# Routing steps dealt out over the mixing slots in PSUM, with GpSimd's products moved and two kinds of spread repeated

## What was changed

The routing, before in two blocks of dependent steps on VectorE, is cut into eleven parts of one or two steps, one part in each of slots 7 to 17. The logits are computed from the centred input at slot 3, and the reciprocal root is multiplied in afterwards, once into the logits and once into the gates; the normalised copy of the input and its broadcast are dropped, and the experts scale the centred input by the gate times the root. The routing's working tiles now lie in PSUM, in bank 1. The experts stand in slots 19 to 26 in a row. GpSimd begins its products when three row sums are done, and the third row sum moves from norm slot 1 to norm slot 0; the first two row sums come after the back part's work in their slots. TensorE repeats the same spread: twice for mixing slots below 18 and for the first window, three times for the next six windows. The queries already lay in PSUM for VectorE's products, in another bank.

```diff
@@ slots
-        LOGIT, ROUTE1, ROUTE2, G_TURN = 8, 10, 12, 13
-        XG = [15, 17, 19, 21, 23, 24, 25, 26]
+        LOGIT, G_COPY, G_TURN = 3, 17, 18
+        ROUTE_SLOTS = range(7, 18)
+        XG = [19, 20, 21, 22, 23, 24, 25, 26]
@@ tiles
+        psL, psM, psH, psG, psI = [ps[:, 1, 32 * k:32 * k + 32].rearrange("p (t e) -> p t e", e=EXPERTS) for k in range(5)]
@@ GpSimd
                 if front:
+                    if main:
+                        pl.wait_ge(S["vsum_step"], 5 * i + 3)
                     products(m, range(len(BY_POOL)))
                 if back:
-                    pl.wait_ge(S["lnA_bc"], j + 1)
+                    pl.wait_ge(S["gs_ready"], j + 1)
                     power("lnB", rs[:], var[:], j)
@@ TensorE
-                if s == slots[4]:
+                if s == slots[4] and tag != "lnA":
...
-            def r_spread(i, n):
+            def r_spread(i, n, times):
...
+                for _ in range(times):
+                    m = pe.matmul(psW, spread[0:gr, n % KW, :], rT[:, n // KW, :], start=True, stop=True)
+                m.then_inc(S["r_spread"], 1)
...
+            def e_spread(o, times):
+
+                for _ in range(times):
+                    m = pe.matmul(psE[:, o % 4, :], spread[0:ge, o % NB, :], eT[:, o // NB, :], start=True, stop=True)
+                m.then_inc(S["e_spread"], 1)
...
-                            e_spread(o + AHEAD)
+                            e_spread(o + AHEAD, 2 if o < G_TURN else 1)
...
-                                r_spread(i, 0)
+                                r_spread(i, 0, 2)
                             if n + 1 < WINS:
-                                r_spread(i, n + 1)
+                                r_spread(i, n + 1, 3 if n < 6 else 1)
...
                 if s == LOGIT:
-                    pe.wait_ge(S["lnA_xn"], i + 1)
+                    pe.wait_ge(S["lnA_cent"], i + 1)
+                    pe.wait_ge(S["wx_ready"], i)
                     for t in range(TILES):
-                        m = pe.matmul(psA[:, 1, EXPERTS * t:EXPERTS * (t + 1)], xn[:, P * t:P * t + P], rw[:], start=True, stop=True)
+                        m = pe.matmul(psL[:, t, :], xc[:, P * t:P * t + P], rw[:], start=True, stop=True)
@@ ScalarE
+                if s == G_COPY:
+                    ac.wait_ge(S["gs_ready"], i + 1)
+                    ac.wait_ge(S["g_turned"], i)
+                    ac.activation(gate[:], psG, ACT.Copy).then_inc(S["g_ready"], 1)
@@ VectorE: parts 0, 3 and 10 of the eleven
+                if part == 0:
                     ve.wait_ge(S["logit_mm"], i + 1)
+                    ve.wait_ge(S["lnA_rs"], i + 1)
+                    ve.tensor_tensor(psL, psL, per_tile(rs[:]), ALU.mult).then_inc(S["route_step"], 1)
...
+                if part == 3:
+                    ve.wait_ge(S["route_step"], k + 4)
+                    ve.scalar_tensor_tensor(out=psM, in0=psL, scalar=0.0, in1=rank[:], op0=ALU.is_equal, op1=ALU.mult)\
+                        .then_inc(S["route_step"], 1)
+                    ve.wait_ge(S["route_step"], k + 5)
+                    ve.tensor_reduce(top[:, 1, :], psM, AX.X, ALU.min).then_inc(S["route_step"], 1)
...
+                if part == 10:
+                    ve.wait_ge(S["route_step"], k + 17)
+                    ve.tensor_tensor(psG, psH, hot[:], ALU.add).then_inc(S["gates"], 1)
+                    ve.wait_ge(S["gates"], i + 1)
+                    ve.tensor_tensor(gate_rs[:], psG, per_tile(rs[:]), ALU.mult).then_inc(S["gs_ready"], 1)
...
-                if s == ROUTE1:
-                    route(i, 0)
-                if s == ROUTE2:
-                    route(i, 1)
+                if s in ROUTE_SLOTS:
+                    route(i, ROUTE_SLOTS.index(s))
...
-                    ve.tensor_tensor(xg[:, e % 2, :], xn[:], psA[:, 0, :], ALU.mult).then_inc(S["xg_ready"], 1)
+                    ve.tensor_tensor(xg[:, e % 2, :], xc[:], psA[:, 0, :], ALU.mult).then_inc(S["xg_ready"], 1)
...
-                    if main and VERT <= s < VERT + 2:
-                        row_sums(i, s - VERT)
...
-                        if main and n in (1, 4, 5):
-                            row_sums(i, (1, 4, 5).index(n) + 2)
+                        if main and n in (0, 4, 5):
+                            row_sums(i, (0, 4, 5).index(n) + 2)
...
                     if back:
                         back_dve(s, j)
+                    if main and VERT <= s < VERT + 2:
+                        row_sums(i, s - VERT)
```

More of the change, by code:

```diff
@@ L154, in program @@
         rs = sb("rs", [P, TILES])
-        logit = sb("logit", [P, TILES, EXPERTS])
-        hot = sb("hot", [P, 2, TILES, EXPERTS])
-        rt = sb("rt", [P, 4, TILES, EXPERTS])
+        hot = sb("hot", [P, TILES, EXPERTS])
         top = sb("top", [P, 8, TILES])
         gate = sb("gate", [P, TILES, EXPERTS])
+        gate_rs = sb("gate_rs", [P, TILES, EXPERTS])
         gT = sb("gT", [EXPERTS, PIX])
@@ L197, in program @@
             rc_turned rcT_ready rs_spread u_ready final_mm x1_ready
-            lnA_mean lnA_cent lnA_sq lnA_var lnA_v lnA_rs lnA_bc lnA_xn
+            lnA_mean lnA_cent lnA_sq lnA_var lnA_v lnA_rs
             lnB_mean lnB_cent lnB_sq lnB_var lnB_v lnB_rs lnB_bc lnB_xn
             lnC_mean lnC_cent lnC_sq lnC_var lnC_v lnC_rs lnC_bc lnC_xn
-            logit_mm route_step gap_ready exp_ready g_ready g_turned gT_ready g_spread xg_ready moe_mm xa_ready
+            logit_mm route_step gap_ready exp_ready gates g_ready gs_ready g_turned gT_ready g_spread xg_ready moe_mm xa_ready
             conv_mm xb_ready wx_mm wx_ready stats_ready xb_stored wx_stored
@@ L685, in r_spread @@
                     pe.wait_ge(S["win_ready"], i * WINS + n)
-                pe.matmul(psW, spread[0:gr, n % KW, :], rT[:, n // KW, :], start=True, stop=True)\
-                    .then_inc(S["r_spread"], 1)
+                for _ in range(times):
+                    m = pe.matmul(psW, spread[0:gr, n % KW, :], rT[:, n // KW, :], start=True, stop=True)
+                m.then_inc(S["r_spread"], 1)
             def var_y(i, n):
@@ L708, in turn_var @@
                 m.then_inc(S["var_turned"], 1)
-            def e_spread(o):
-                pe.matmul(psE[:, o % 4, :], spread[0:ge, o % NB, :], eT[:, o // NB, :], start=True, stop=True)\
-                    .then_inc(S["e_spread"], 1)
+            def e_spread(o, times):
+                for _ in range(times):
+                    m = pe.matmul(psE[:, o % 4, :], spread[0:ge, o % NB, :], eT[:, o // NB, :], start=True, stop=True)
+                m.then_inc(S["e_spread"], 1)
             def rs_spread(i, n, front):
@@ L735, in back_pe @@
                 if s == LOGIT:
-                    pe.wait_ge(S["lnA_xn"], i + 1)
+                    pe.wait_ge(S["lnA_cent"], i + 1)
+                    pe.wait_ge(S["wx_ready"], i)
                     for t in range(TILES):
-                        m = pe.matmul(psA[:, 1, EXPERTS * t:EXPERTS * (t + 1)], xn[:, P * t:P * t + P], rw[:], start=True, stop=True)
+                        m = pe.matmul(psL[:, t, :], xc[:, P * t:P * t + P], rw[:], start=True, stop=True)
                     m.then_inc(S["logit_mm"], 1)
+                if s in [G_TURN] + XG[:-1]:
+                    e = ([G_TURN] + XG).index(s)
+                    if e:
+                        pe.wait_ge(S["xg_ready"], i * EXPERTS + e)
+                    else:
+                        pe.wait_ge(S["gs_ready"], i + 1)
+                    for t in range(TILES):
+                        m = turn(psA[:, 0, P * t:P * t + P], gate_rs[:, t, e:e + 1].to_broadcast([P, P]), ident[:])
+                    m.then_inc(S["g_spread"], 1)
                 if s == G_TURN:
@@ L744, in back_pe @@
                     m.then_inc(S["g_turned"], 1)
[L745 to L751, removed]
                 if s in XG:
@@ L821, in round_pe @@
                             pe.wait_ge(S["eT_ready"], 4 * m + 2)
-                            e_spread(0)
-                            e_spread(1)
+                            e_spread(0, 1)
+                            e_spread(1, 1)
                         if front and n == WINS - 1:
-                            e_spread(2)
+                            e_spread(2, 1)
                         if main:
@@ L867, in ln_act @@
                     if tag == "lnB":
-                        ac.wait_ge(S["lnA_xn"], i + 1)
+                        ac.wait_ge(S["xg_ready"], EXPERTS * (i + 1))
                     if tag == "lnC":
@@ L940, in back_act @@
                 ln_act("lnA", A_SLOTS, s, i)
-                if s == ROUTE1:
+                if s == ROUTE_SLOTS[6]:
                     ac.wait_ge(S["gap_ready"], i + 1)
                     ac.activation(top[:, 3, :], top[:, 2, :], ACT.Exp).then_inc(S["exp_ready"], 1)
+                if s == G_COPY:
+                    ac.wait_ge(S["gs_ready"], i + 1)
+                    ac.wait_ge(S["g_turned"], i)
```

(57 more changed lines are left out.)

## What the kernel has to compute

```python
x = x + outlook_attention(_ln_c(x))             # 3x3 windows, 8 heads, norm of each window position, summed
t = _ln_t(tokens(x))                            # layer norm A
router_probs = softmax(t @ router_w + router_b) # 8 experts
top_p, top_i = top_k(router_probs, 2)
top_p = top_p / sum(top_p)
x = x + sum over k of top_p[k] * (t @ expert_w[top_i[k]] + expert_b[top_i[k]])
x = x + converged_channel_conv(_ln_c(x))        # layer norm B, one folded matrix
wx = batchnorm(_ln_t(x) @ W.T)                  # layer norm C
y[t] = sigmoid(wx[t] + y[t-1] @ V.T)            # 4096 steps
x = x + y
```

## Where the time went without the edit

| what | value |
|---|---|
| median of the runs | 8486.43 us |
| profiled execution: time, span | 8491.08 us, 8489.4 us |
| first and last of the 64 additions at line 1246, one a chunk | 182.1 and 6181.2 us |
| busy over the span: PE, DVE, ACT, POOL | 85%, 60%, 27%, 42% |
| spread of mixing weights (L712), mean of one | 437 ns |
| spread of window reciprocals (L686), mean of one | 419 ns |
| GpSimd product (L496), mean of one | 1490 ns |
| mixing product on VectorE (L1289), mean of one | 684 ns |
| mean granted TensorE clock | 0.924 |

### Profiler output for the unedited kernel

How to read it: one execution, slowest core, us unless ns; L and a number is a source line. 1 busy time by engine, 2 the same in 40 slices (tenths; PEclk the granted TensorE clock), 3 DMA queues, 4 the chain that set the end, 5 groups by cost and what they waited for, 6 DMA issues and landing times.

```text
span 8489.4 us, 167770 instructions
## 1 busy us (share of the span) xinstructions
PE 7191.8 (85%) x60172; PEld 3604.0 (42%) x60877; DVE 5129.1 (60%) x8044; ACT 2327.9 (27%) x6530; POOL 3566.6 (42%) x2669
## 2 busy tenths in 40 slices
PE   6888888888888888888888888888889999999998
PEld 2434444444434444444444444444344444444444
DVE  5888888888788888888888888788810000000000
ACT  1222222222222222222222222222223333333333
POOL 4555556555555555555655565556500000000000
PEclk8899989998899988899899898998989999999999
DMA  0000000000000000000000000000000000000000
GB/s 13 12 11 16 13 11 11 11 17 11 11 11 14 14 11 11 11 16 13 11 11 16 13 11 11 11 17 11 11 20 22 22 22 22 22 22 22 22 22 22
DMA packets 149312, 128.84 MB, mean 15 GB/s; under 512 B 16024, under 2 KB 116512, under 8 KB 149280
## 3 DMA queue, kind: packets, MB, share of 16 engines
q1 hardware_dynamic: 149280, 128.43, 5.0%
HBM read 78.07 MB, written 50.33 MB: 15 GB/s over the span
## 4 chain that ended last, share of the span: by engine, by line
PE 35%; issue 32%; DVE 24%; ACT 4%; DMA 2%; POOL 2%; DVEq 1%; SPq 0%; POOLq 0%; ACTq 0%
PE ps L549 7%; PE ps L758 5%; DVE prod_d L1076 3%; PE ps L827 3%; PE ps L636 3%; PE ps L795 3%; DVE win L1300 2%; DMA out<-hs 2%; PE ps L712 2%; DVE win L1289 1%; POOL hs L363 1%; DVE win L1202 1%; PE ps L596 1%; PE ps L607 1%; DVE rt L1224 1%
## 5 line engine op out<-in xcount | busy, mean ns | idle before, releaser
L293 DVE TENSOR_SCALAR ps<-hs,tiny 128x256 f32<-128x256 f32 x128 | 93.7, 733 | 2118.3 <-ACT hs L347 2114.5
L335 PE MATMUL ps<-spread,ident_b 128*128 128x512 bf16 x3415 | 1328.1, 390 | 0.2 <-issue 0.2
L496 POOL TENSOR_TENSOR prod_p<-q,k_pad 128x512 f32<-128x512 f32 x768 | 1120.4, 1490 | 433.5 <-PE ps L636 423.9
L327 PE MATMUL ps<-hs,v_rec 128*32 128x8 f32 x32768 | 1017.9, 186 | 211.7 <-ACT hs L347 208.9
L347 ACT ACTIVATE hs<-ps 128x8 f32<-128x8 f32 x4096 | 725.9, 177 | 1521.7 <-PE ps L327 1521.7
L327 PEld LDWEIGHTS ps<-hs,v_rec 128*32 128x32 f32 x32768 | 644.8, 108 | 1115.5 <-ACT hs L347 1115.1
L363 POOL TENSOR_TENSOR hs<-hs 128x256 f32<-128x256 f32 x128 | 109.2, 853 | 2137.8 <-ACT hs L347 2137.8
L712 PE MATMUL ps<-eT,spread 120*128 120x512 bf16 x1600 | 612.7, 437 | 381.8 <-DVE win L1289 367.9
L1289 DVE TENSOR_TENSOR ev<-ps,v_pad 128x512 f32<-128x512 f32 x1280 | 838.3, 684 | 140.8 <-PE ps L712 140.8
L484 POOL TENSOR_TENSOR rs<-var,minus_half 128x4 f32<-128x4 f32 (+1 forms) x256 | 326.1, 1274 | 1361.1 <-DVE var L1047 1322.7
L535 POOL TENSOR_TENSOR rsy<-vary,minus_half 128x16 f32<-128x16 f32 (+1 forms) x192 | 433.2, 2268 | 799.4 <-DVE vary L1146 799.4
(11 more groups left out here) (210 smaller groups left out, 12164.8 us busy)
## 6 DMA issues: line engine op xcount, KB each, us to landing
xh<-x_halo SPq DMA_DIRECT2D x64, 384.0 KB, 3.3
xres<-x_halo SPq DMA_DIRECT2D x64, 256.0 KB, 3.4
xb_scratch<-xb SPq DMA_DIRECT2D x64, 256.0 KB, 3.5
wx_scratch<-wx SPq DMA_DIRECT2D x64, 256.0 KB, 2.0
hs<-wx_scratch SPq DMA_DIRECT2D x32, 512.0 KB, 3.9
hs<-xb_scratch SPq DMA_DIRECT2D x32, 512.0 KB, 4.3
out<-hs SPq DMA_DIRECT2D x32, 512.0 KB, 5.1
ok<-valid SPq DMA_DIRECT2D x64, 20.0 KB, 1.8
```

The source lines that it names most:

```text
L327: m = pe.matmul(psZ[32 * g:32 * g + 32, h, IMGS * j:IMGS * (j + 1)], v_rec[:, 32 * g:32 * g + 32], prev, start=False, stop=True, skip_grou ...
L335: pe.matmul(ps[:, 7, :], ident_b[:], spread[:, 0:4, :], start=True, stop=True, skip_group_check=True)
L496: pl.tensor_tensor(rows(prod_p[:, n % POOL_RING, :]), rows(q[:]), head_shift(k_pad, SEQ[BY_POOL[n]]), ALU.mult).then_inc(S["prod_pool"], 1)
```

## On the chip

The edit saved 2.5% of the run time.

The changed kernel took 8271.47 us (median of four runs, 8269.63 to 8274.26) against 8480.1 us for the kernel before (median of four runs, 8447.44 to 8496.16). The ratio is 0.9751, with a 95% interval of 0.9733 to 0.9769. That is 208.6 us less, or 3.26 us for each of the 64 chunks.

The account below looks back on a forecast made before the run. VectorE and TensorE wait for each other in turn in 64 chunks of about 95.2 us. Mixing saves 4 to 5, row sums 1.6 + 0.4, norm stage costs 1.5 to 2: net 4.7 us, 300 us in all; 8,190 us (8,030 to 8,400).

Parts of the forecast that it names:

- Stretched routing steps: Routing in the chunk phase: VectorE steps stretched while GpSimd adds columns; about 2 us a chunk to be saved.
- TensorE's clock: Around routing, clock falls to 0.63, then 0.50; experts at full clock give the unsized rest of mixing's saving.
- the doubled spreads: TensorE's repeated spreads in mixing: a cost of some 2 us a chunk, set against the mixing saving.
- Mixing: The 31 us of mixing in each chunk: to lose 4 to 5 us, net of the doubled spreads.
- Row sums: Row sums beside GpSimd's seven products: to lose 1.6 + 0.4 us a chunk.
- The norm slots: Norm stage: all twelve GpSimd products fall there, the second layer norm needs the power behind them; cost 1.5 to 2 us.
- The other side: Norm stage paced by GpSimd's products, TensorE waiting: costs 8 us a chunk against 6 saved, about 8,610 us; slower 0.13.

## Looking back

### Why the forecast was right, and which of its terms were not

The forecast of 8,190 us (8,030 to 8,400) had the direction, and 8271.47 us lies in the range. The saving was 3.3 us a chunk where 4.7 were forecast.

**The main cause.** The routing no longer stops TensorE. Mixing of one chunk fell from 34.76 to 29.65 us in the mean, and the granted clock is 1.00 throughout, where in the kernel before it was 0.50 to 0.63 in the routing and 0.50 to 0.82 behind it. Two parts of the change bring this about together, with the repeated spreads to hold the clock: the routing's tiles in PSUM, and its steps dealt out. With the tiles put back into SBUF, and nothing else, mixing took 35.45 us and the kernel 8645.63 us; with the steps put back into two blocks, though the steps themselves took no longer (4.8 us a chunk), mixing took 33.07 us and the kernel 8484.22 us, as slow as before. A third part keeps the gain: the hold, by which GpSimd starts its products only after three row sums. Without it mixing stays at 29.65 us, but the time from the last mixing product to the first norm product is 14.10 us in place of 8.41, and the kernel took 8595.51 us. Any one of the three undone loses the whole gain. What the earlier logits, the dropped normalised copy and the experts' new slots give by themselves was not measured.

**Stretched routing steps: right in kind, and too small.** The forecast read a 1.154 us subtraction of 4 elements as a wait beside GpSimd, and counted 2 us for such waits. Summed over the routing's steps in the kernel before (each mean less the 0.16 to 0.19 us that such a step takes unhindered) they are 4.5 us a chunk. With the tiles in SBUF most of the dealt-out steps with two SBUF inputs took 0.48 to 1.30 us where they take 0.19 in PSUM; all steps together took 6.7 us more, and mixing took 5.8 us more. The Trainium skill's page "SBUF — State Buffer", section "SBUF: two separate sides", says that a VectorE operation in a mode that uses both its ports, or with two SBUF inputs (this one only against a GpSimd operation that reads SBUF), and a GpSimd operation exclude each other for a whole instruction. The steps agree in the main: the longest took 1.30 us, about one GpSimd addition of 1.27 us, and reductions, with one input, stay at 0.17 to 0.19. Two steps with two SBUF inputs did not wait (0.18 and 0.19 us), and the addition of a constant, with one input, took 1.27 us; no run shows in which mode it ran. The row sum that met GpSimd's products does not agree: it waited over several instructions, to the end of the burst (8.17 us for an addition of 1.75), and there the measurement decides.

**TensorE's clock: right in direction, but the spreads were booked on the wrong side.** The forecast charged about 2 us a chunk for the doubled spreads. Issued once, they made the kernel slower, 8349.15 us: the clock fell to 0.64 in the routing slots and mixing took 1.3 us more. They fill time in which TensorE waits for VectorE and keep it at the upper of its two levels, 2.4 GHz (granted clock 1.00 throughout mixing). The page "TensorE: Matmul & The Clock Gate", section "Part 1: The HAM clock gate", of the Trainium skill puts it as "the default state is throttled, and activity releases the throttle"; the runs agree in that the kernel with the repeats has the higher clock in these slots, 1.00 against 0.64.

**Mixing: 4 to 5 us forecast, 5.1 measured.** Two errors cancelled, and that the term came out is luck. The spreads gave 1.3 us where 2 were charged, and the rest gave 3.8 us (34.76 less the 30.98 with single spreads) where the forecast's terms come to about 6.5 (4.5 and the 2 charged). The 31 us that the forecast took for mixing is the sum of three stretches that end before the last mixing products; up to the last one it is 34.76 us.

**Row sums: 2 us forecast, 0.4 measured.** This is the term that failed most. The additions did fall from 3.36 and 2.13 us to 1.77 and 1.75. In the kernel before with only the hold, the time from the last mixing product to the first norm product fell by 2.06 us, so the price was right for the old order. In the changed kernel the two sums stand behind the last expert product, one on either side of the addition of the experts' sum; before, the first of them stood ahead of the last expert product. In the kernel before with only the hold, where both sums also take 1.75 us, this stretch is 6.71 us, and VectorE does not wait before the last expert product and the addition of the experts' sum (start, duration):

```profile
3075.78 0.68 DVE L1260 TENSOR_TENSOR xg<-xn,ps 128x512 f32<-128x512 f32 x1
3078.05 0.68 DVE L1263 TENSOR_TENSOR xa<-x,ps 128x512 f32<-128x512 f32 x1
```

In the changed kernel, at 8.41 us, it waits for TensorE before both (start, duration, idle before):

```profile
3065.55 0.69 DVE L1291 TENSOR_TENSOR xg<-xc,ps 128x512 f32<-128x512 f32 x1 [0.74 <-PE ps L552]
3068.55 0.69 DVE L1294 TENSOR_TENSOR xa<-x,ps 128x512 f32<-128x512 f32 x1 [0.65 <-PE ps L766]
```

So the old order hid the first row sum behind TensorE's work for the experts, and the new one does not; the two waits are 1.4 of the 1.7 us. The order was not changed back by itself.

**The norm slots: 1.5 to 2 us forecast, 2.4 measured.** The reason was right. The twelve products take 17.75 us in one burst and the power behind them 2.53, and in the chain that ended last the norm slots run through them:

```profile
3086.13 5.08 POOL prod_p L497 x3
3091.21 2.50 POOL rs L485
...
3093.85 0.62 PE ps L552 x4
```

TensorE's broadcast for layer norm B starts when the power is done. The hold alone on the kernel before gives the same 27.36 us. Without the hold the norm slots still took 26.80 us with the repeated spreads, and 25.58 us with single spreads and the old places of the row sums; so something else limits them just below, and how it splits stays open.

**The other side.** The forecast's way to a slower kernel was that GpSimd's twelve products pace the norm slots, at 8 us a chunk, a price for which it gave no working. They do pace them, at 2.4 us. The greater danger lay where the forecast saw only a cost: the first row sum, which met GpSimd's burst in the kernel before too, and waited it out in nine of 46 rounds (7.2 us; 3.36 us in the mean of all), takes 8.2 us with the new routing if the products are not held. The wait that the forecast charged is what keeps the gain: the new routing with single spreads, the old places of the row sums and no hold took 8589.07 us, 1% slower than the kernel before.

### What to carry to other kernels

Small dependent steps on VectorE cost more than their length when another engine waits for them: deal them out so that each fits between two products that feed TensorE, and keep one operand of each in PSUM if GpSimd works in SBUF at that time; in this kernel either without the other gained nothing (8484 us with PSUM and no dealing out, 8646 us with dealing out and no PSUM, against 8480). Before an engine is made faster, look at what its early end will meet: a burst of GpSimd products that cost one row sum 1.6 us in the mean before (3.36 less its own 1.75) cost it 6.4 us (8.17 less 1.75). Repeated matmuls in idle slots can pay through the clock (78 us here), if a window shows that the clock falls there without them.

### What the runs showed of the hardware that was not expected

A VectorE addition with both inputs in SBUF can be kept waiting over several GpSimd instructions, not only to the end of one: 8.17 us for a row sum of 1.75 us, until seven back-to-back products had ended. In the changed kernel such additions got in between products: with all twelve products in the norm slots, the two row sums there took 2.000 and 2.261 us in the mean. The kernel before shows both: of 46 rounds the first row sum waited out the burst in nine (7.2 us) and got in between two products in the others (1.8 to 2.7 us). What decides which it is was not settled.

The same code can run in rounds with a longer or a shorter time at the lower clock. With the products held on the old routing, the first three rounds mixed for 34.2 to 34.3 us; from the fourth on mixing took 37.8 to 38.2 us, and in the 11.2 us behind the routing of one of these rounds the clock was at 0.50, with TensorE busy 10.67 us and VectorE only 5.34 us. The kernel before went to and fro between the two kinds (34.1 to 34.4 us in 37 of 46 rounds, 37.0 in nine). So a round read from such a trace is not every round, and the means above hold both kinds. When the routing no longer stops TensorE, they are gone: all 48 rounds of the changed kernel between 1000 and 5500 us mixed for 29.64 to 29.67 us.
